# Feed-forward transposes moved from TensorE to VectorE blocks and DMA

## The edit

In the steady steps VectorE transposes a group of normalised tokens within 32x32 blocks, and 16 transfers per group, each of one 32x32 block position in all four tiles, put the blocks into their places in SBUF. The scaled output goes the same way back. ScalarE and VectorE then read the tokens, the statistics and the output normalisation read the output, from SBUF and no longer from PSUM. The output statistics and the variance now stand behind the token remainder (`lo_xt`), and two third-layer remainders have come ahead of the wait for the reciprocal root. The first two groups of tokens and the last two outputs keep TensorE's transposes.

```diff
+            def move_xt2(g):
+                sp.wait_ge(xb2_ready, g - 1)
+                blocks = xt_full.rearrange("p (t k s) -> p t k s", k=QUADS, s=Q)
+                for k in range(QUADS):
+                    for c in range(QUADS):
+                        sp.dma_start(blocks[c * Q:(c + 1) * Q, :, k, :],
+                                     xb2[k * Q:(k + 1) * Q, :, c * Q:(c + 1) * Q]).then_inc(xt2_moved, 16)
+
+            def move_y(g):
+                sp.wait_ge(yb_ready, g + 1)
+                blocks = yb.rearrange("p (t k s) -> p t k s", k=QUADS, s=Q)
+                for k in range(QUADS):
+                    for c in range(QUADS):
+                        sp.dma_start(y_tok[k * Q:(k + 1) * Q, :, c * Q:(c + 1) * Q],
+                                     blocks[c * Q:(c + 1) * Q, :, k, :]).then_inc(y_moved, 16)
+
+            move_xt2(2)
+            move_xt2(3)
+            with sp.Fori(2, G - 2) as g:
+                move_y(g - 2)
+                move_xt2(g + 2)
+                sp.wait_ge(out_ready, g - 1)
+                store(g - 2)
...
+            def round_xt(g, moved=True):
+                if moved:
+                    act.wait_ge(xt2_moved, MOVES * (g - 1))
+                    act.copy(xt_hi[:, 0, :], xt_full).then_inc(xt2_hi_ready, 1)
...
+            def transpose_blocks_x1(g, ins, first=False):
+                both = Steps(v, xn2_step, g - 2)
+                both.then(ins)
+                if not first:
+                    v.wait_ge(xt2_moved, MOVES * (g - 2))
+                v.transpose(xb2.rearrange("p t c -> p (t c)"),
+                            xn2[:].rearrange("p t c -> p (t c)")).then_inc(xb2_ready, 1)
+
+            def transpose_blocks_y(g, first=False):
+                v.wait_ge(yt_ready, g + 1)
+                if not first:
+                    v.wait_ge(y_moved, MOVES * g)
+                v.transpose(yb, yt[:]).then_inc(yb_ready, 1)
...
-            def y_stats(g):
-                v.wait_ge(y_back, g + 1)
+            def y_stats(g, y=None):
+                if y is None:
+                    v.wait_ge(y_moved, MOVES * (g + 1))
+                    y = y_tok
...
                 gate_h1(g, 3)
+                if has_y:
+                    transpose_blocks_y(g - 2, first_y)
...
                     ins = x1_stats(g + 2)
-                if has_y:
-                    ins = y_stats(g - 2)
-                cols = slice(None) if has_x and has_y else x_cols if has_x else y_cols
-                both_variance(g + 1, ins, cols)
                 if has_3:
                     lo_h3(g - 1, 0)
                     lo_h1(g, 2)
                     lo_h1(g, 3)
                     lo_h3(g - 1, 1)
                 if has_t:
-                    lo_xt(g + 1)
+                    lo_xt(g + 1, moved=not last_stats)
+                if has_y:
+                    ins = y_stats(g - 2)
+                cols = slice(None) if has_x and has_y else x_cols if has_x else y_cols
+                both_variance(g + 1, ins, cols)
+                if has_3:
+                    lo_h3(g - 1, 2)
+                    lo_h3(g - 1, 3)
                 v.wait_ge(both_ready, g + 2)
                 if has_y:
                     normalise_y(g - 2, first_y)
-                if has_3:
-                    lo_h3(g - 1, 2)
                 if has_x:
-                    normalise_x1(g + 2)
-                if has_3:
-                    lo_h3(g - 1, 3)
+                    transpose_blocks_x1(g + 2, normalise_x1(g + 2), last_stats)
                 for c in range(KC - 1):
                     lo_h2(g, c)
...
             def down(g, general, first=False):
                 if not first:
-                    pe.wait_ge(y_ln_ready, g)
+                    pe.wait_ge(yt_ready, g)
...
-                if has_t:
+                if first:
                     transpose_x1(g + 1)
                 up(g, 2, general)
                 up(g, 3, general)
...
-                if has_y:
-                    transpose_y(g - 2)
                 if has_3:
                     for c in range(KC):
                         hidden3(g - 1, c, general)
```

More of the change, by code:

```diff
@@ L52, in layer_kernel @@
     max_first = sum(c[0] < GT for c in max_chunks)
+    MOVES = 16 * 16
     OT = 2
     NG = NT // OT
+    Q = 32
+    QUADS = P // Q
     W1, W2, WH1, WH2, W3 = 0, 1, 2, 2 + KC, 2 + 2 * KC
@@ L104, in layer_kernel @@
         w_x = sb("w_x", [P, C + 1])
+        assert (B - 1) % 3 == 1
+        yb = xn[0][:, 0:GT, :].rearrange("p t c -> p (t c)")
+        xb2 = xn[0][:, GT:NT, :]
+        y_tok = xn[2][:, 0:GT, :]
+        xt_full = xn[2][:, GT:NT, :].rearrange("p t c -> p (t c)")
         with ExitStack() as one:
@@ L225, in layer_kernel @@
         y_back = sem("y_back")
+        xb2_ready = sem("xb2_ready")
+        xt2_moved = sem("xt2_moved")
+        yb_ready = sem("yb_ready")
+        y_moved = sem("y_moved")
         y_ln_ready = sem("y_ln_ready")
+        xn2_step = sem("xn2_step")
         out_ready = sem("out_ready")
@@ L290, in store @@
                              x_sb[:, bass.ts(g, GT), :]).then_inc(out_stored, 16)
-            with sp.Fori(0, G - 1) as g:
+            def move_xt2(g):
[19 more added lines that the diff above has]
+                store(g - 2)
+            for g in range(G - 4, G - 1):
+                if g < G - 2:
+                    move_y(g)
                 sp.wait_ge(out_ready, g + 1)
@@ L457, in hi_weights @@
                 act.copy(w_hi[:, w], w_raw[:, w]).then_inc(w_hi_ready, 1)
-            def round_xt(g):
-                act.wait_ge(t2_done, g + 1)
-                act.copy(xt_hi[:, 0, :], ps_t[:].rearrange("p t c -> p (t c)")).then_inc(xt2_hi_ready, 1)
+            def round_xt(g, moved=True):
+                if moved:
+                    act.wait_ge(xt2_moved, MOVES * (g - 1))
+                    act.copy(xt_hi[:, 0, :], xt_full).then_inc(xt2_hi_ready, 1)
+                else:
+                    act.wait_ge(t2_done, g + 1)
+                    act.copy(xt_hi[:, 0, :], ps_t[:].rearrange("p t c -> p (t c)")).then_inc(xt2_hi_ready, 1)
             act.wait_ge(basis_done, 1)
@@ L497, in _ @@
                 if b == B - 1:
-                    round_xt(0)
+                    round_xt(0, moved=False)
                 exp(b, 6)
@@ L558, in hi_h3, with scale_y, mlp_step @@
                 act.copy(h3_hi[:, c, :], h3_full[:, c % 2, :]).then_inc(h3_hi_ready, 1)
-            def scale_y(g):
+            def scale_y(g, first=False):
                 act.wait_ge(y_done, g + 1)
+                if not first:
+                    act.wait_ge(yb_ready, g)
                 act.activation(yt[:], ps_y[:].rearrange("p t n -> p (t n)"), ACT.Copy,
                                scale=s_down_col[:, 0:1]).then_inc(yt_ready, 1)
-            def mlp_step(g, has_t=True, has_3=True, has_y=True, last_o=False):
+            def mlp_step(g, has_t=True, has_3=True, has_y=True, last_o=False, first_y=False):
                 silu(g, 0)
@@ L574, in mlp_step @@
                 if has_y:
-                    scale_y(g - 2)
+                    scale_y(g - 2, first_y)
                 hi_h1(g, 0)
@@ L591, in mlp_step @@
                 if has_t:
-                    round_xt(g + 1)
+                    round_xt(g + 1, moved=not last_o)
                 if has_3:
@@ L605, in _ @@
             mlp_step(1, has_y=False)
-            with act.Fori(2, G - 1) as g:
+            mlp_step(2, first_y=True)
+            with act.Fori(3, G - 1) as g:
                 mlp_step(g)
@@ L613, in _ @@
                 hi_h3(G - 1, c)
-            scale_y(G - 1)
+            act.wait_ge(y_back, 1)
+            scale_y(G - 1, first=True)
         @block.vector
@@ L771, in normalise_x1, with lo_xt @@
                                           ALU.subtract, ALU.mult)
-                ins.then_inc(xn2_ready, 1)
-            def lo_xt(g):
+                return ins
+            def transpose_blocks_x1(g, ins, first=False):
[7 more added lines that the diff above has]
+                v.wait_ge(yt_ready, g + 1)
+                if not first:
+                    v.wait_ge(y_moved, MOVES * g)
+                v.transpose(yb, yt[:]).then_inc(yb_ready, 1)
+            def lo_xt(g, moved=True):
                 v.wait_ge(xt2_hi_ready, g + 1)
-                v.tensor_tensor(xt_lo[:, 0, :], ps_t[:].rearrange("p t c -> p (t c)"),
+                full = xt_full if moved else ps_t[:].rearrange("p t c -> p (t c)")
+                v.tensor_tensor(xt_lo[:, 0, :], full,
                                 xt_hi[:, 0, :].bitcast(F32), ALU.subtract).then_inc(xt2_ready, 1)
@@ L800, in lo_h3, with normalise_y @@
                                 ALU.subtract).then_inc(h3_ready, 1)
-            def y_stats(g):
-                v.wait_ge(y_back, g + 1)
+            def y_stats(g, y=None):
+                if y is None:
+                    v.wait_ge(y_moved, MOVES * (g + 1))
+                    y = y_tok
+                else:
```

(33 more changed lines are left out.)

## The computation

```python
x = x + _layernorm(attention(_layernorm(x)))
x = x + _layernorm(ffn(_layernorm(x)))

def ffn(x):                      # ternary weights, a scale per output column
    h = silu(tlin(x, w1_w, w1_s)) * tlin(x, w2_w, w2_s)    # 128 -> 512
    h = gelu(tlin(h, h1_w, h1_s))                          # 512 -> 512
    h = gelu(tlin(h, h2_w, h2_s))                          # 512 -> 512
    return tlin(h, w3_w, w3_s)                             # 512 -> 128
```

## Baseline

| What | Value |
|---|---|
| TensorE busy / VectorE busy / ScalarE busy / GpSimd busy | 93% / 72% / 74% / 24% of the span |
| Share of TensorE in the chain that ended last | 83% |
| Granted TensorE clock, mean | 0.988 |
| One step of the loop (413.00 to 434.40, first silu to first silu) | 21.40 us |
| Output statistics of a group, four on VectorE (L805) | 0.87 us together |
| The variance chain behind them (441.88 to 442.69) | 0.8 us |
| Reciprocal root on GpSimd (L356) | 1.65 us |
| Normalising the output (L813) / the tokens (L769), four each | 1.36 us / 2.10 us |
| Remainder of one 128x512 tile on VectorE (L794) | 0.69 us |
| Store of one group, issue to landing | 2.3 us |

### Profiler output for the unedited kernel

One profiled execution on the slowest core, in us unless ns is written; L12 is line 12 of the kernel. 1 busy time (PEld: TensorE's weight loads), 2 busy tenths in 40 slices (PEclk: granted clock), 3 DMA queues, 4 the chain that ended last, 5 costly groups with the idle time before them and its releaser, 6 DMA issues.

```text
span 560.8 us, 7724 instructions
## 1 busy us (share of the span) xinstructions
PE 523.9 (93%) x2324; PEld 398.1 (71%) x2324; DVE 404.6 (72%) x1158; ACT 417.6 (74%) x729; POOL 132.3 (24%) x160
## 2 busy tenths in 40 slices
PE   5788998998998978999999999999999999999993
PEld 3456666666665656888887888888888888888782
DVE  3676687686686946867967967976977877876744
ACT  3276767767764558897897887887987988888862
POOL 5223542543543202011211201202202102112021
PEclk9999999999999979999999999999999999999997
DMA  6630000000000000000000000000000000000001
GB/s 189 234 97 2 2 1 0 1 2 0 1 1 1 0 3 2 0 0 20 19 0 19 3 15 19 0 19 19 0 19 19 0 19 19 0 19 19 0 20 38
DMA packets 19096, 11.75 MB, mean 21 GB/s; under 512 B 897, under 2 KB 17666, under 8 KB 19074
## 3 DMA queue, kind: packets, MB, share of 16 engines
q1 hardware_dynamic: 19074, 11.48, 6.8%
HBM read 7.28 MB, written 4.19 MB: 20 GB/s over the span
## 4 chain that ended last, share of the span: by engine, by line
PE 83%; DVE 7%; POOL 3%; ACT 3%; issue 2%; DMA 1%; POOLq 0%; SPq 0%
PE ps_h L1172 41%; PE ps_yt L1004 9%; PE ps_g L1172 5%; PE ps_y L1172 5%; PE ps_u L1172 5%; PE ps_prep L950 3%; PE ps_prep L1017 3%; PE ps_s L986 2%; PE ps_s L988 2%; PE ps_max L966 2%; POOL w_lo L362 2%; DVE row_max L684 1%; PE ps_max L972 1%; DVE max_junk L680 1%; PE ps_y L1222 1%
## 5 line engine op out<-in xcount | busy, mean ns | idle before, releaser
L1172 PE MATMUL ps_h<-h_hi,w_hi 128*128 128x512 f32 x512 | 204.5, 399 | 1.7 <-ACT h_full L542 1.1
L1172 PE MATMUL ps_h<-h_lo,w_hi 128*128 128x512 f32 x512 | 202.2, 395 | 0.0
L1172 PEld LDWEIGHTS ps_h<-h_hi,w_hi 128*128 128x128 f32 x512 | 96.2, 188 | 25.8 <-DVE h_lo L789 1.7
L1172 PEld LDWEIGHTS ps_h<-h_lo,w_hi 128*128 128x128 f32 x512 | 96.3, 188 | 22.0
L356 POOL TENSOR_TENSOR ln_rstd<-ln_var,minus_half 128x8 f32<-128x8 f32 (+1 forms) x19 | 27.9, 1468 | 246.8 <-DVE ln_var L250 246.8
L783 DVE SCALAR_TENSOR_TENSOR h_full<-ps_u,scales,gate 128x512 f32<-128x512 f32 x64 | 47.7, 748 | 48.8 <-ACT gate L531 48.7
L1004 PE MATMUL ps_yt<-probs,xa 128*128 128x512 f32 (+1 forms) x192 | 78.3, 504 | 2.9 <-POOL probs L345 2.8
L542 ACT ACTIVATE h_full<-ps_h,scales 128x512 f32<-128x512 f32 x64 | 44.1, 689 | 31.1 <-PE ps_h L1172 22.6
L435 ACT ACTIVATE probs<-ps_s 128x512 f32<-128x512 f32 (+1 forms) x96 | 45.5, 493 | 24.7 <-PE ps_s L988 23.7
L794 DVE TENSOR_TENSOR h_lo<-h_full,h_hi 128x512 fp32r<-128x512 f32 x64 | 44.0, 702 | 17.8 <-ACT h_hi L547 17.8
L799 DVE TENSOR_TENSOR h_lo<-h_full,h_hi 128x512 fp32r<-128x512 f32 x64 | 43.6, 685 | 16.8 <-ACT h_hi L558 16.8
(11 more groups left out here) (111 smaller groups left out, 936.7 us busy)
## 6 DMA issues: line engine op xcount, KB each, us to landing
out_dram<-x_sb SPq DMA_DIRECT2D x16, 256.0 KB, 2.3
x_sb<-x_dram SPq DMA_DIRECT2D x7, 512.0 KB, 3.7
w_raw<-w_mlp_t_dram SPq DMA_DIRECT2D x1, 2816.0 KB, 12.0
x_sb<-x_dram SPq DMA_DIRECT2D x2, 256.0 KB, 3.1
w_basis<-w_basis_dup_t_dram SPq DMA_DIRECT2D x1, 64.0 KB, 3.1
w_v_sb<-w_v_dram SPq DMA_DIRECT2D x1, 64.0 KB
w_o_sb<-w_o_t_dram SPq DMA_DIRECT2D x1, 64.0 KB
w_vx<-b_v_dram SPq DMA_DIRECT2D x1, 0.5 KB
```

The lines of the kernel that those rows point to most:

```text
L1172: ins = pe.matmul(bank, w[:, chunk, cols], h[:, k, :], start=(k == 0 and n == 0), stop=(k == len(weights) - 1 and n == len(passes) - 1))
```

## Forecast, written ahead of the run

The output's round trip in VectorE's order was to close the loop at 28.5 us instead of 21.40: 7.1 us more in 12 full steps, some 4.3 in the last two, about 90 us; forecast 650 us, range 607 to 708.

## Timing with the edit

Slower: a run takes 22.8% more time than it did.

The changed kernel takes 689.51 us (684.62 to 690.90) against 560.92 us before: the ratio is 1.2279, with a 95% interval of 1.2225 to 1.2334. The step of the feed-forward loop went from 21.40 to 30.97 us.

A forecast was written before the change was run, and what follows sets the result against it.

The forecast's parts named there:

- TensorE sets the pace, and its transposes are worth 7 us at best: Feed-forward loop: matmuls fill the 21.40 us step; tokens' transposes save almost nothing, output's 0.47 us, some 7 us over 14 steps.
- VectorE stops at the statistics until all transfers have landed: VectorE's order, output's round trip: 16 transfers issued 0.47 us apart take 7.5 us, the last landing about 2.3 us later.
- 12 steps at 7.1 and two at 4.3: Feed-forward loop: added us per step, 12 full steps and the last two without the token part, about 90 us together.
- The prediction's loop: From one fourth gate product's end through output transfers, statistics, h2 remainder and silu to the next: 28.5 us instead of 21.40.
- The 16 transfers overlap, so that the block arrives within 3 us: Rival, output's transfers: arrival hidden behind VectorE's other work, the output transposes' saving stays, 554.5 us; chance of faster 0.05.
- Small pieces may make it longer: Output's transfers: with so small pieces the last landing may take longer than about 2.3 us; no size given.
- The tail from the statistics to the h2 remainder: VectorE and GpSimd: statistics 0.87, variance 0.8, root 1.65 with 0.2 handover, normalising 1.36 and 2.10, block transpose about 0.7 us.
- 4.45 us from the h2 remainder to the silu, 5.87 from there to the gate: ScalarE: 4.45 us to the next silu (4.80 less 0.35 of idle), then 5.87 to the fourth gate product's end.
- TensorE's gaps may cost granted clock as well: TensorE in the feed-forward loop: its idle gaps may also lower its granted clock; no size given.

## Looking back

### Why the prediction was right, and where its sum was short

The main cause: the output of a group now takes a round trip through 16 transfers, issued one after another by SyncE, and VectorE, which works in a fixed order, stands still for it before the output's statistics. With everything of the change kept but the statistics reading the output without that wait, the kernel took 604.23 us instead of 689.51: 85.3 of the 128.6 us lost. The second cause is the place of the statistics: with them moved behind the token remainder in the kernel before (and two third-layer remainders with them, as in the change), with no transfer at all, it took 587.08 us, 25.8 us more. The remaining 17 us, from there to the 604.23, go mostly with TensorE's clock; that is read from the trace, and no run tested it. In the run without the wait, six steps at a granted clock of 1.00 took 23.6 us, and six others, at 0.87 to 0.93, took 24.9 to 26.4. Thirteen successive steps took 318.4 us, and would have taken 306.1 with the twelve full ones at 23.63 and the shorter last one as it was, so the clock makes about 12 us. The rest, about 5 us, lies for the most part ahead of these steps, which begin at 243.75 there and at 237.64 with only the statistics moved; its cause stays open. These three parts add up in this order of taking things away; another order would share them differently.

**"TensorE sets the pace, and its transposes are worth 7 us at best": right for the tokens' half, not tested alone for the output's.** The prediction said that the tokens' transposes on TensorE hide behind a wait for the gate product. With the tokens alone moved to blocks and transfers the kernel took 561.39 us against 561.32 before (ratio 1.0009, 0.9984 to 1.0033), and TensorE still waited for that product. The 0.47 us of the output's transposes could not show in the changed kernel, because TensorE then stood idle 7.80 us per step, waiting for VectorE's gate product.

**"VectorE stops at the statistics until all transfers have landed": right in mechanism, the term was too small.** The prediction had 10.5 us from the fourth gate product (the last silu times up projection of a step) to the statistics: a block transpose of 0.7, 16 issues at 0.47, and 2.3 to landing (1.8 were measured). Measured for the whole were 12.95. The term that was mis-sized most is the pace of the issues: 0.64 us (16 in 10.3 us), not the 0.47 read between small loads at the kernel's start. Fifteen such distances and 1.8 us from the last issue to its landing make 11.5 us where the prediction had 9.8. Why these issues lie further apart than those of the loads stays open. Another part had not been in the sum at all: the queue was busy when the output was ready. The block transpose ended at 467.50, but SyncE was still at the tokens' issues until 467.15 and then at the store of another group, and the first issue of the output came at 468.29, 0.8 us later. With 0.6 us for the block transpose that makes the 12.95 measured, 2.45 more than predicted in each step, or 34 us over 14 steps. The prediction's own terms, 12 steps at 7.1 and two at 4.3, add up to 94 us, which it put down as "about 90"; 94 and 34 make 128, against 128.6 measured.

**The loop that closes is not quite the one predicted.** The prediction's loop runs from the output's round trip over the h2 remainder (the remainder of the second hidden layer), the silu and the gate product to the next output. But VectorE's order ends in the tokens' block transpose, which starts 16 more issues in the same queue, and these held the queue 0.8 us longer than the next output needed. So 32 issues, a store, one landing and VectorE's tail make the 30.97 us of a step, and the predicted loop, 0.8 us shorter, ran beside it. That two loops were so nearly equal is why the predicted sum came so close; this part of the agreement is luck.

**"The 16 transfers overlap, so that the block arrives within 3 us": the rival didn't come true.** Each transfer lands 1.8 us after its issue, so about three are on their way at a time, but the issues alone spread over 10.3 us.

**"Small pieces may make it longer": not shown.** With 8 transfers instead of 16 the kernel took 616.25 us, with 16 of half the size 690.46. The count of transfers matters; half the bytes, in half as many pieces of the same 128 bytes, change nothing. Larger pieces were not tried. The Trainium skill, "DMA: Bandwidth & Descriptors", section "Anatomy of one DMA — SWDGE (gpsimd) path", says of transfers issued by GpSimd that about 2.0 us of each are fixed, mostly the completion, and that the sequencer's dispatch takes about 50 ns. These transfers are issued by SyncE, and the traces come near that fixed part: 1.8 us to landing at either size. The 0.64 us by which their issues lie apart are the number that counts here.

**"The tail from the statistics to the h2 remainder": right.** The sum of 7.7 us from the rows of before stands against 7.88 measured. It is this tail, once beneath other remainders, that makes the statistics' later place cost 25.8 us without any transfer.

**"4.45 us from the h2 remainder to the silu, 5.87 from there to the gate": nearly right.** The first was 3.98: the prediction took off one idle stretch of ScalarE (0.35), but before the gelu ahead of it there was another of 0.34, waiting for TensorE:

```profile
432.06 0.69 ACT L542 ACTIVATE h_full<-ps_h,scales 128x512 f32<-128x512 f32 x1 [0.34 <-PE ps_h L1172]
```

These two slacks, 0.69 us together, are also why the tokens' block transpose, which starts the h2 remainder 0.8 us later, cost nothing with the tokens alone in blocks. The second stretch was 6.17, at a granted clock of 0.51. In the run without the wait it took 5.51 us in a step at 1.00, and 6.17 in one at 0.57.

**"TensorE's gaps may cost granted clock as well": right, but the changed kernel hardly paid for it.** The granted clock of the stretch in which TensorE stood still, and of the one behind it, was 0.50 to 0.51, which is the 1.2 GHz level, and matmuls started 0.43 us apart instead of 0.23. That makes the way from the silu to the fourth gate product 0.66 us longer, but by these rows it cost no time: the output still waited 0.8 us for the queue. It became visible when the wait was taken away: about 12 us.

The change is a poor trade by the rows alone: two groups of transposes that TensorE did in 0.60 us each became two VectorE passes of 0.7 us and 32 transfers. The Trainium skill, "VectorE: DVE Perf Modes", sections "The three transpose paths" and "Rules for kernel authors", says that VectorE transposes within 32x32 blocks only, and advises TensorE for a 128x128 transpose where a result in PSUM will do. This case agrees: of the 12.95 us from the gate product to the statistics the transpose pass takes 0.70, and nearly all the rest goes with placing the blocks.

### What to carry to other kernels

Before data is sent around by transfers, find the consumer in its engine's fixed order and compare the whole round trip (number of issues times their spacing, plus landing, plus what the queue still has to issue) with the other work that stands between: the tokens' trip of the same 16 transfers, alone, had most of a step and cost nothing (561.39 us); the output's had too little and cost 85 us. A queue that serves both trips has to be counted as an engine of its own: here its 32 issues and what starts them closed the loop. Cut the number of transfers, not their size, or let the consumer come one step later; neither a split over two issuing queues nor a later consumer was tried here. And taking work off a busy engine paid nothing where that work was hidden behind another wait, as the tokens' transposes were.

### What the runs showed of the hardware

- A transfer within SBUF occupied SyncE's queue for 0.60 us, and starts lay 0.64 us apart, with 8 KB as with 16 KB, and landed 1.8 us after its issue; small loads at the start of the kernel before lay 0.47 us apart.
- TensorE's clock did not follow the length of a gap alone. In the run without the wait, TensorE stood still 2.8 us before the third up projection in each of two successive steps, and the first had a granted clock of 1.00 and the second 0.87. With only the statistics moved, the gaps were 1.7 to 1.9 us; two of the steps shown kept 1.00, and the third, after a gap of 1.89 us, had 0.93.
- VectorE's pass that transposes 128x512 float32 in 32x32 blocks takes 0.70 to 0.71 us, as long as a plain subtraction of the same size (0.69).
